# Attention and mixture of experts: the output projection of the second half as fp16 products of high and low parts

## The diff under test

In the second half of the units (except for the first block projected there, which the first half normalised) each normalised tile of `oT` is cast to fp16 by ScalarE (`oh_hi`), and VectorE subtracts that from `oT` into a second fp16 tile (`oh_lo`). The weights `wo_s` are multiplied by 16 at the start and split in the same way at the beginning of the second half. One fp32 product becomes high x high, high x low and low x high in fp16; the residual divides by 16. The last block's projection stays in fp32.

```diff
@@ -151,6 +151,8 @@
         lblk = [w.bitcast(F16).rearrange("p (b s n) -> p b s n", b=8, s=2) for w in lout]
+        oh_hi, oh_lo = (wf[:, 2048 * i:2048 * (i + 1)].rearrange("p (a g n) -> p a g n", a=2, g=NG) for i in (1, 2))
+        wo_hi, wo_lo = (wf[:, 6144 + 256 * i:6400 + 256 * i].rearrange("p (g n) -> p g n", g=NG) for i in range(2))
         yg = wf[:, 0:2048].bitcast(F32).rearrange("p (a c n) -> p a c n", a=2, c=4)
@@ -222,6 +224,10 @@
         dve_on = sem("dve_on")
+        act_oh = sem("act_oh")
+        dve_ol = sem("dve_ol")
+        act_wo = sem("act_wo")
+        dve_wo = sem("dve_wo")
         pe_wo = sem("pe_wo")
@@ -536,6 +542,7 @@
             router_weights()
+            step(nc.gpsimd.tensor_scalar(wo_s[:], wo_s[:], WS, None, ALU.mult))
             for s in range(3, NSB):
@@ -718,6 +725,12 @@
+            def out_high(b, par, k):
+
+                act.wait_ge(dve_on, b + 1)
+                nc.scalar.activation(oh_hi[:, (k // 2) % 2, k % 2, par * T:(par + 1) * T],
+                                     oT[:, (k // 2) % 2, k % 2, par * T:(par + 1) * T], ACT.Copy).then_inc(act_oh, 1)
+
             def max_T(w, b=4):
@@ -736,7 +749,7 @@
-            def body(it, first, last):
+            def body(it, half, first, last):
                 for k in range(UPI):
@@ -755,13 +768,19 @@
                         max_T(u + 1)
+                    if half == 1 and not f and not (last and k == 3):
+                        out_high(u * 2 - 2, 0, k + 3)
                     exp(u, 4, f)
...
                         late_weights(late)
+                    if half == 1 and f:
+                        nc.scalar.activation(wo_hi, wo_s[:], ACT.Copy).then_inc(act_wo, 1)
                     exp(u, 5, f)
                     exp(u, 6, f)
+                    if half == 1 and not f and not (last and k == 3):
+                        out_high(u * 2 - 1, 1, k + 3)
                     if nxt:
@@ -822,17 +841,17 @@
                 act.wait_ge(sp_ws[e], 32)
-            body(0, True, False)
+            body(0, 0, True, False)
             for it in range(1, NIT // 2):
-                body(it, False, False)
+                body(it, 0, False, False)
             for bb in range(2):
...
                 hidden_out(t)
-            body(NIT // 2, True, False)
+            body(NIT // 2, 1, True, False)
             with act.Fori(NIT // 2 + 1, NIT - 1) as it:
-                body(it, False, False)
-            body(NIT - 1, False, True)
+                body(it, 1, False, False)
+            body(NIT - 1, 1, False, True)
             for bb in range(2):
@@ -986,6 +1005,12 @@
+            def out_low(b, par, k):
+                dve.wait_ge(act_oh, b - NU + 1)
+                cols = slice(par * T, (par + 1) * T)
+                V.tensor_tensor(oh_lo[:, (k // 2) % 2, k % 2, cols], oT[:, (k // 2) % 2, k % 2, cols],
+                                oh_hi[:, (k // 2) % 2, k % 2, cols], ALU.subtract).then_inc(dve_ol, 1)
+
             def last_experts():
@@ -997,14 +1022,14 @@
                 a2 = acc[:, NC - 4 + 2 * bb:NC - 2 + 2 * bb, :]
-                V.tensor_tensor(a2, bank[7 - bb][:, 0:256].rearrange("p (c d) -> p c d", c=2), a2,
-                                ALU.add).then_inc(dve_out, 1)
+                V.scalar_tensor_tensor(a2, bank[7 - bb][:, 0:256].rearrange("p (c d) -> p c d", c=2), 1.0 / WS, a2,
+                                       ALU.mult, ALU.add).then_inc(dve_out, 1)
...
                 a4 = acc[:, bass.ds(s * 4, 4), :]
-                V.tensor_tensor(a4, bank[7].rearrange("p (c d) -> p c d", c=4), a4,
-                                ALU.add).then_inc(dve_acc, 1)
+                V.scalar_tensor_tensor(a4, bank[7].rearrange("p (c d) -> p c d", c=4), 1.0 / WS, a4,
+                                       ALU.mult, ALU.add).then_inc(dve_acc, 1)
@@ -1061,8 +1086,16 @@
                             k_low(u + 3, k + 3)
+                        split_out = half == 1 and not f and not (last and k == 3)
+                        if n == 4 and split_out:
+                            out_low(u * 2 - 2, 0, k + 3)
+                        if n == 4 and half == 1 and f:
+                            dve.wait_ge(act_wo, 1)
+                            V.tensor_tensor(wo_lo, wo_s[:], wo_hi, ALU.subtract).then_inc(dve_wo, 1)
                         if n == 5 and not f:
                             normalise(u * 2 - 1, 1, k + 3, it * 2 + (k + 1) // 2 - 1)
+                        if n == 7 and split_out:
+                            out_low(u * 2 - 1, 1, k + 3)
                         if n == 6 and half == 1 and not f and not (last and k == 3):
@@ -1304,12 +1337,21 @@
-            def out_proj(s, sbp, kdone):
+            def out_proj(s, sbp, kdone, parts):
                 pe.wait_ge(dve_kl, kdone)
-                pe.wait_ge(dve_on, 4 * s + 4)
+                if parts:
+                    pe.wait_ge(dve_wo, 1)
+                    pe.wait_ge(dve_ol, 4 * s + 4 - NU)
+                else:
+                    pe.wait_ge(dve_on, 4 * s + 4)
                 for tc in range(4):
...
                     for g in range(NG):
+                        if parts:
+                            mm(bank[7][:, t], oh_hi[:, sbp, g, t], wo_hi[:, g, :], start=(g == 0), stop=False)
+                            mm(bank[7][:, t], oh_hi[:, sbp, g, t], wo_lo[:, g, :], start=False, stop=False)
+                            ins = mm(bank[7][:, t], oh_lo[:, sbp, g, t], wo_hi[:, g, :], start=False, stop=(g == NG - 1))
+                            continue
                         ins = mm(bank[7][:, t], oT[:, sbp, g, t], wo_s[:, g, :], start=(g == 0), stop=(g == NG - 1))
@@ -1355,7 +1397,7 @@
                         if n == 5 and k % 2 == 1 and not (first and half == 0 and k == 1):
-                            out_proj(sbu - 1, (k // 2 + 1) % 2, kdone)
+                            out_proj(sbu - 1, (k // 2 + 1) % 2, kdone, half == 1 and not (first and k == 1))
                         if n == 7:
```

## The program it belongs to

```python
xn = layernorm(x)
q = (xn @ Wq.T).reshape(b, t, 8, 32)
kv = xn @ Wkv_down.T
k = (kv @ Wk_up.T).reshape(b, t, 8, 32)
v = (kv @ Wv_up.T).reshape(b, t, 8, 32)
attn = softmax(einsum('bqhd,bkhd->bhqk', q, k) * 32 ** -0.5)
att = einsum('bhqk,bkhd->bqhd', attn, v).reshape(b, t, 256) @ Wo.T
e = mod(floor(xn @ wr + br), 8)          # one expert for each token
moe = relu(xn @ W1[e] + b1[e]) @ W2[e] + b2[e]
out = x + att + moe
```

## Where the time went without the edit

| | us |
|---|---|
| time, median of 3 runs | 499.79 (497.24 to 501.47) |
| the profiled execution's own time | 499.12 |
| its span in the trace | 497.3 |
| TensorE matmul busy | 451.5 (91%) |
| TensorE weight load busy | 319.5 (64%) |
| VectorE busy | 416.7 (84%) |
| ScalarE busy | 346.7 (70%) |
| GpSimd busy | 377.4 (76%) |

### Its profile

The page is one execution under the profiler, slowest core; times in us unless marked ns, Lnnn a source line. Parts: engine busy times, 40 slices in busy tenths (PEclk is TensorE's granted clock), DMA queues, the critical chain, the costliest instruction groups (busy, mean ns, idle before and its releaser), DMA issues.

```text
span 497.3 us, 15091 instructions
## 1 busy us (share of the span) xinstructions
PE 451.5 (91%) x4992; PEld 319.5 (64%) x4992; DVE 416.7 (84%) x884; ACT 346.7 (70%) x864; POOL 377.4 (76%) x394
## 2 busy tenths in 40 slices
PE   1677879999989889978999999997999999999997
PEld 1356445665646546557999999984656656656555
DVE  6998987788999998866888878886698898988986
ACT  3777466777777777747777777765687677776775
POOL 4646388888888988825777777776788888988983
PEclk9695899999999999999999999999899999999999
DMA  8994823576675778695788888845364555755522
GB/s 250 314 221 129 269 71 97 119 137 134 145 195 123 194 219 259 180 262 173 237 265 258 271 254 261 267 131 102 86 141 126 155 114 134 150 135 111 112 82 91
DMA packets 82826, 86.74 MB, mean 174 GB/s; under 512 B 10608, under 2 KB 66384, under 8 KB 82768
## 3 DMA queue, kind: packets, MB, share of 16 engines
q1 hardware_dynamic: 78672, 77.60, 57.7%
q0 software_dynamic: 4096, 8.40, 7.1%
HBM read 38.61 MB, written 22.04 MB: 122 GB/s over the span
## 4 chain that ended last, share of the span: by engine, by line
PE 56%; DVE 16%; POOL 9%; DMA 6%; issue 5%; SPq 4%; ACT 3%; ACTq 0%; DVEq 0%; POOLq 0%
PE psum L1271 8%; DVE negm L979 6%; PE psum L1236 6%; PE psum L1255 6%; PE psum L1394 5%; POOL xsort L593 4%; PE psum L1313 4%; PE psum L1286 3%; PE psum L1377 3%; POOL padd L627 3%; PE psum L1395 3%; PE psum L1379 3%; PE psum L1378 3%; DMA stk<-mT 3%; PE psum L1184 2%
## 5 line engine op out<-in xcount | busy, mean ns | idle before, releaser
L707 ACT ACTIVATE prob<-psum 128x512 f32<-128x512 f32 x256 | 150.1, 593 | 91.1 <-PE psum L1255 90.3
L979 DVE TENSOR_REDUCE negm<-psum 128x2 f16<-128x512 f32 x256 | 170.7, 683 | 40.3 <-PE psum L1236 39.1
L627 POOL TENSOR_TENSOR padd<-prob 128x512 f32<-128x512 f32 x104 | 126.4, 1216 | 30.3 <-ACT prob L707 24.1
L1236 PE MATMUL psum<-stk 96*128 96x256 f16 x512 | 101.1, 280 | 10.7 <-DVE negm L979 9.7
L575 POOL TENSOR_TENSOR padd<-xTl,padd 128x512 f16<-128x512 f32 x71 | 82.1, 1157 | 36.8 <-DVE padd L1089 36.8
L1255 PE MATMUL psum<-stk 97*128 97x256 f16 x512 | 97.4, 274 | 5.2 <-DMA stk<-mT 2.9
L777 ACT ACTIVATE xTl<-psum,xn_all 128x128 f32<-128x128 f32 x284 | 80.9, 368 | 27.5 <-POOL padd L575 20.8
L593 POOL DMA_INDIRECT xsort<-xn_all,pos x64 | 69.9, 1092 | 14.1 <-issue 13.6
L1236 PEld LDWEIGHTS psum<-stk 96*128 96x128 f16 x512 | 42.2, 98 | 51.4 <-DVE negm L979 26.1
L607 POOL DMA_INDIRECT xn_all<-ysort,pos x64 | 65.8, 1029 | 11.1 <-issue 8.2
L1271 PE MATMUL psum<-prob,vt 128*32 128x256 f32 x1024 | 70.1, 392 | 0.0
(11 more groups left out here) (164 smaller groups left out, 881.0 us busy)
## 6 DMA issues: line engine op xcount, KB each, us to landing
stk<-split SPq DMA_DIRECT2D x192, 128.0 KB
xn_all<-wsplit SPq DMA_DIRECT2D x71, 258.0 KB, 4.4
xsort<-oT SPq DMA_DIRECT2D x9, 512.0 KB, 4.8
xTh<-xsort SPq DMA_DIRECT2D x18, 256.0 KB, 4.3
ysort<-xTh SPq DMA_DIRECT2D x18, 256.0 KB, 3.7
out<-acc SPq DMA_DIRECT2D x15, 256.0 KB
acc<-x SPq DMA_DIRECT2D x3, 1024.0 KB, 7.3
xn_all<-W SPq DMA_DIRECT2D x12, 256.0 KB, 4.0
```

What stands on the lines that cost most here:

```text
L627: nc.gpsimd.tensor_tensor(padd[:, bb, hs], prob[:, bb, hs, 0, :], prob[:, bb, hs, 1, :], ALU.add).then_inc(pool_add, 1)
L707: nc.scalar.activation(prob[:, bb, h, :, :].rearrange("p a c -> p (a c)"), bank[st_bank(u, n)], ACT.Exp, scale=SCALE).then_inc(act_exp, 1)
L979: V.tensor_reduce(negm[:, k % 2, col:col + 2], bank[n % 2].rearrange("p (a c) -> p a c", a=2), AX.X, ALU.max, negate=True).then_inc(dve_ma ...
L1236: ins = mm(bank[n % 2][:, qc * T:(qc + 1) * T], stk[0:96, s, 1, h, t0 + qc * P:t0 + (qc + 1) * P], stk[0:96, s, 0, h, t0:t0 + T], start=Tr ...
```

## Timing with the edit

Slower: a run takes 0.6% more time than it did.

The kernel with the change takes 502.57 us (median of 32 runs, 498.72 to 506.06), the kernel before, timed beside it, 499.95 us (32 runs). The ratio is 1.006, with a 95% interval of 1.0039 to 1.0081: slower by 3.0 us, between 2.0 and 4.0. The ratio leaves out five slow executions of the kernel before, more than 1.5% above its fastest; without that the two medians are 2.6 us apart. The profiled execution took 504.34 us with a span of 502.4 us.

The account below looks back on a forecast made before the run. TensorE was taken as the limit from about 350 us to the end, with VectorE level after the change. 499.8 less 3.3 us saved on projections plus 3 us of waits gave 499.5 us, no change, range 495 to 507.

Parts of the forecast that it names:

- the saving: Seven changed projections on TensorE: 1.79 us falls to 1.32 each, about 0.47 us back, 3.3 us in all, all on the path.
- The cost of the splits: Stalls from the added casts and subtractions in the second half, entered in the sum as 3 us.
- What bounds the kernel: From about 350 us TensorE is the limit, 49.39 us busy of 50; after the change VectorE, at about 50, stands level.
- The price of a subtraction: Each of 28 added 128x256 subtractions on VectorE takes 0.42 to 0.56 us, 12 to 16 us in all.
- the bad case of 506 us: Subtractions at 0.7 us, 19.6 in all, saturate VectorE; late maxima hold TensorE: about 506 us. Slower by over 1%: chance 0.25.
- What comes back as waits: TensorE waits for VectorE's row maxima, held up behind subtractions: some 1 to 4 us come back.
- The casts: 28 added casts on ScalarE, 0.38 us each, 11 us in all, should fit its 43.7 us idle before the exponentials.
- The scaling: Scaling the residual and the weights costs next to nothing.

## Looking back

### Why the prediction was wrong

The forecast was 499.5 us, no change; the kernel became slower by 3.0 us (1.006, 95% interval 1.0039 to 1.0081). The main cause is what the splits into high and low parts put on VectorE. Its 28 subtractions, 19.4 us of work, cut its idle time across the changed projections from 15.1 to 4.5 us. Row maxima came late, and TensorE stood idle there for 7.4 us instead of 3.0, while the cheaper projection saved it 2.5 us of work. Taken from one trace each, this stretch grew by 1.9 us (134.23 to 136.13). The rest, 1.1 us of the 3.0 by difference, lies outside it and isn't settled. The one suspect that was tried is the scaling of the weights: alone it gave a ratio of 1.0033 (0.9997 to 1.0069).

The step that failed is the saving: 3.3 us were said to be "all of it on the path", and 1.5 us of it reached the path. The cost of the splits was said to be 3 us and came out at 3.4.

- *What bounds the kernel.* It was said that TensorE is the limit before the change and VectorE would stand level with it after. Right: from 400 to 450 us VectorE went from 45.66 to 49.23 us busy of 50, and TensorE from 49.39 to 47.74.
- *What TensorE saves.* Predicted: 0.47 us in each of seven projections, 3.3 us, all on the path. One projection did shrink by 0.44 us, which would make 3.1 us for seven. But with the fp16 projection alone, with no cast and no subtraction, the stretch became shorter by only 1.5 us (134.23 to 132.70): TensorE had 2.8 us less work and 1.2 us more idle time. Where both splits were present the fp16 projection was worth 1.4 us (137.51 to 136.13). The timed ratio of the projection alone, 0.9948 (0.9908 to 0.9989), is 2.6 us and can't tell 1.5 from 3.1. Why the idle time rose isn't shown; VectorE's expert sums took 21.1 us instead of 18.3 in that kernel.
- *The price of a subtraction.* Predicted: 0.42 to 0.56 us, 12 to 16 us in all. Measured: 0.69 us on average, 19.4 us in all, which is the price that had been set aside for the bad case of 506 us. The normalisation on the same shape, with one operand in PSUM, stays at 0.41; the subtraction reads two SBUF tiles, and only the last two of the 28, which ran when GpSimd had no more additions, took 0.43 and 0.42 us.
- *What comes back as waits.* Predicted: 1 to 4 us of waits of TensorE for row maxima, 3 in the sum. The kind of wait is right: with both splits beside the fp16 projection the stretch is 3.4 us longer than with the projection alone (132.70 to 136.13), 2.6 us with only the subtractions and 1.0 us with only the casts. Against the kernel before, all of TensorE's idle time in the stretch rose by 4.4 us, just above the stated 4; 1.2 us of it come with the projection alone, and 3.2 us are put down to row maxima by the waits of the scores (1.6 to 4.8). So the second half comes out at 3.4 less 1.5, +1.9 us, and not at -0.3: 1.8 us of the miss are the saving, 0.4 the splits. In timed ratios, leaving the subtractions out of the whole change took the kernel to 0.9984 (0.9952 to 1.0017), leaving the casts out to 1.0027 (0.9993 to 1.0061).
- *The casts.* It was said that they fit into ScalarE's idle time. They fit, and no subtraction waited for one; still they cost 1.0 us beside the projection alone and 0.8 us beside the subtractions (135.29 to 136.13), by single traces. A cast stands just ahead of ScalarE's copy of the values (`vt`), and in the stretch TensorE's weight loads wait for that copy for 1.6 us in each trace with the casts and not at all in the three without them that were compared. Whether this wait makes up the cost isn't shown.
- *The scaling.* It was said to cost next to nothing. Whether this held is open. The 0.87 us instruction stands between GpSimd's normalising steps; these then lasted 1 to 3 us longer in all six traces that have it, and TensorE's clock dipped at 75 to 80 us in all six and in none of the three without. With the scaling moved behind the normalising steps the whole change gave 1.0022 (0.9985 to 1.0058). The traces put the six 2 to 6 us behind the three at the first expert sum of the second half, the times of the kernel with the scaling alone give 0.7 to 1.7 us, and the times of four others of the six leave -1.1 to 0.3 us for it once the growth of the stretch is taken off. The traced executions aren't typical in this: those six took 0.5 to 1.8 us more than the medians of their kernels, the one with the late scaling 2.2 us less.
- *The other side.* The case of 506 us said: at 0.7 us each the subtractions saturate VectorE and every late row maximum holds TensorE. It had the right mechanism and the right price of the subtraction. It gave too much for it: idle time was not gone (7.0 us were left before the row maxima from 345 to 500 us), the key additions cost 12.5 us instead of 14.7, and the expert sums 16.9 instead of 18.3.

### What to carry to other kernels

Before work goes to a second engine, set its price at the highest that this engine's like instructions show, and hold it against that engine's idle time: when most of the idle time is used up, late results reach the engine that was the limit before the sum of busy times says so. A shorter instruction on an engine that is 98% busy is worth its whole length only if its partner can keep up; here 3.1 us were worth 1.4 to 1.5. And an instruction of less than a microsecond in the setup may not be free when it stands between steps for which other engines wait. Here that stayed open, and putting it behind them is the safe choice.

### What the runs showed of the hardware

A VectorE instruction that reads two SBUF tiles is stretched by GpSimd's addition. The two engines in the kernel after, VectorE first:

```profile
408.01 0.64 DVE L1011 TENSOR_TENSOR xn_all<-oT,xn_all 128x256 f16<-128x256 f32 x1
...
417.92 0.65 DVE L1011 TENSOR_TENSOR xn_all<-oT,xn_all 128x256 f16<-128x256 f32 x1
```

```profile
407.11 1.27 POOL L634 TENSOR_TENSOR padd<-prob 128x512 f32<-128x512 f32 x1 [0.20 <-ACT prob L714]
...
417.01 1.27 POOL L634 TENSOR_TENSOR padd<-prob 128x512 f32<-128x512 f32 x1
```

```profile
476.64 1.42 DVE L1011 TENSOR_TENSOR xn_all<-oT,xn_all 128x256 f16<-128x256 f32 x1
```

```profile
476.48 1.29 POOL L634 TENSOR_TENSOR padd<-prob 128x512 f32<-128x512 f32 x1
```

All three subtractions end 0.27 to 0.29 us after GpSimd's addition does (408.65 after 408.38, 418.57 after 418.28, 478.06 after 477.77), whether they began 0.9 us into it or 0.16. The Trainium skill, page "SBUF — State Buffer", section "Who interferes with whom", says that a VectorE instruction with two SBUF inputs contends with a GpSimd instruction that reads SBUF. The trace agrees: up to 1.42 us beside the addition, 0.42 and 0.43 us for the two that ran when GpSimd had no more additions. Sixteen others took 0.70 to 0.72 us; some of them, as that at 411.89 us, began beside one of GpSimd's gathers and just ahead of its next addition, and what stretches those isn't shown.

TensorE's granted clock can fall behind a gap in one execution and stay full in another. In all nine traces TensorE sat idle for 2.23 us before the scores, waiting for a row maximum. The kernel before and then the kernel after:

```profile
72.94 0.39 PE L1236 MATMUL psum<-stk 96*128 96x256 f16 x2 [2.23 <-DVE negm L979]
73.17 0.38 PE L1255 MATMUL psum<-stk 97*128 97x256 f16 x2
73.48 1.07 PE L1271 MATMUL psum<-prob,vt 128*32 128x256 f32 x16
```

```profile
75.07 0.61 PE L1269 MATMUL psum<-stk 96*128 96x256 f16 x2 [2.23 <-DVE negm L998]
75.47 0.64 PE L1288 MATMUL psum<-stk 97*128 97x256 f16 x2
76.04 1.94 PE L1304 MATMUL psum<-prob,vt 128*32 128x256 f32 x16
```

Before, the sixteen passes over the values took 1.07 us at 2.4 GHz (granted 1.00); after, 1.94 us, with the clock at 0.66 over 75 to 80 us, much of it at the 1.2 GHz level. Why the same gap was followed by a full clock in one and half a clock in the other isn't shown. The dip went with the early scaling in nine traces out of nine, but not with how late the gap fell: the scores behind it start at 74.83 us with the scaling late, where the clock stayed full, and at 74.58 us with the casts and the projection, where it was 0.66 over 75 to 80 us.
